# Sharing the low parts of the first refilled expert weights between VectorE and GpSimd

### Which function is being tuned?

```python
router_logits = x @ gate_w
scores = sigmoid(router_logits)
_, selected = top_k(scores + expert_bias, 2)
top_scores = take_along_axis(scores, selected, 1)
top_scores = top_scores / (top_scores.sum(-1, keepdims=True) + 1e-20)
shared = silu(x @ shared_gate_w) * (x @ shared_up_w) @ shared_down_w
comb = zeros((T, 16)).at[arange(T)[:, None], selected].add(top_scores)
for e in range(16):
    g, u = split(x @ experts_gate_up[e], 2, axis=-1)
    routed = routed + comb[:, e:e + 1] * (silu(g) * u @ experts_down[e])
out = x + shared + routed
```

### What does the change do?

DVE makes the low part of unit 4 (slot 0, the first refilled one), after the gated product of unit 2. Pool waits for that, makes the one of unit 5, waits until DVE has made the low part of unit 4's down weight, and then makes those of units 6 and 7. Its loop starts one round later, and the wait for the router is gone.

```diff
@@ gpsimd
-            pool.wait_ge(route_step, ROUTER_STEPS)
-            with pool.Fori(1, E // RING) as i:
+            pool.wait_ge(gu_ready, RING + 1)
+            split_expert(1, 1)
+            pool.wait_ge(dn_ready, RING + 1)
+            for s in range(2, RING):
+                split_expert(1, s)
+            with pool.Fori(2, E // RING) as i:
                 for s in range(RING):
                     split_expert(i, s)
             split_expert(E // RING, 0)
@@ vector
             def unit(i, s, dn_on):
                 m = RING * i + s
                 gated(m, s)
+                if isinstance(m, int) and m == RING - 2:
+
+                    dve.wait_ge(gu_hi_ready, RING + 1)
+                    dve.wait_ge(gu_ready, RING)
+                    dve.tensor_tensor(gu_lo[:, 0], ring_gu[:, 0].rearrange("p k f -> p (k f)"),
+                                      gu_hi[:, 0].bitcast(F32), ALU.subtract).then_inc(gu_ready, 1)
                 if isinstance(m, int) and m == RING - 1:
```

### What did one profiled run look like?

One profiled execution on the slowest core, in us unless ns is written; L12 is line 12 of the kernel. 1 busy time (PEld: TensorE's weight loads), 2 busy tenths in 40 slices (PEclk: granted clock), 3 DMA queues, 4 the chain that ended last, 5 costly groups with the idle time before them and its releaser, 6 DMA issues.

```text
span 342.0 us, 6828 instructions
## 1 busy us (share of the span) xinstructions
PE 330.5 (97%) x2231; PEld 298.0 (87%) x2231; DVE 270.2 (79%) x466; ACT 228.5 (67%) x409; POOL 218.3 (64%) x135
## 2 busy tenths in 40 slices
PE   6999989999999999999999999999999999999995
PEld 5888868898999999999999989899987897799994
DVE  2686898897988989889889889676549736489996
ACT  3799559657687777777777675992256675266761
POOL 3676709978699599499588686853325873127540
PEclk9999999999999999999999999999999999999999
DMA  6810389587886895885875976994042045005530
GB/s 178 277 33 26 91 193 207 155 193 170 204 196 136 203 205 127 208 201 128 203 177 117 205 176 171 217 283 156 2 152 96 0 155 154 3 0 142 173 101 32
DMA packets 32565, 49.98 MB, mean 146 GB/s; under 512 B 5536, under 2 KB 23072, under 8 KB 32544
## 3 DMA queue, kind: packets, MB, share of 16 engines
q1 hardware_dynamic: 32544, 49.72, 57.8%
HBM read 20.08 MB, written 0.26 MB: 59 GB/s over the span
## 4 chain that ended last, share of the span: by engine, by line
PE 74%; SPq 6%; DVE 6%; POOL 3%; DMA 3%; ACT 3%; issue 3%; DVEq 0%; ACTq 0%; POOLq 0%
PE bank L583 11%; PE bank L584 10%; PE bank L585 10%; PE pair L583 9%; PE pair L584 9%; PE pair L585 9%; SPq L284 6%; POOL pT L453 2%; PE bank L981 2%; DMA ctx_raw<-in_ctx_dram 2%; PE bank L1011 2%; PE pair L933 1%; DMA pT<-blocks 1%; DVE blocks L1666 1%; PE bank L974 1%
## 5 line engine op out<-in xcount | busy, mean ns | idle before, releaser
L453 POOL TENSOR_TENSOR pT<-pT,pT_hi 128x1024 fp32r<-128x1024 f32 x54 | 129.5, 2419 | 42.2 <-ACT pT_hi L1270 42.0
L1260 ACT ACTIVATE probs<-probs,lowest 128x2048 f32<-128x2048 f32 x32 | 64.4, 2014 | 24.5 <-DVE lowest L1655 24.4
L1270 ACT ACTIVATE pT_hi<-pT 128x1024 fp32r<-128x1024 f32 x56 | 57.6, 1054 | 14.1 <-DMA pT<-ctx_raw 9.5
L583 PE MATMUL bank<-pT_hi,ctx_lo 128*128 128x256 f32 x224 | 64.2, 287 | 0.2 <-POOL pT L453 0.2
L584 PE MATMUL bank<-pT,ctx_hi 128*128 128x256 f32 x224 | 64.1, 286 | 0.0
L585 PE MATMUL bank<-pT_hi,ctx_hi 128*128 128x256 f32 x224 | 63.5, 284 | 0.0
L583 PE MATMUL pair<-ctxT_hi,qk_lo 128*128 128x512 f32 x128 | 52.1, 407 | 1.3 <-DVE lowest L1655 1.3
L585 PE MATMUL pair<-ctxT_hi,qk_hi 128*128 128x512 f32 x128 | 50.1, 391 | 0.0
L584 PE MATMUL pair<-ctxT_lo,qk_hi 128*128 128x512 f32 x128 | 50.1, 391 | 0.0
L1655 DVE CUSTOM_DVE_ANT_0 probs<-pair,mask_bias,lowest 128x1024 f32<-128x1024 f32 x32 | 41.0, 1281 | 10.6 <-PE pair L585 9.6
L453 POOL TENSOR_TENSOR ctx_lo<-ctx_raw,ctx_hi 128x512 fp32r<-128x512 f32 (+1 forms) x19 | 31.4, 1666 | 23.3 <-DVE route L2045 8.5
(11 more groups left out here) (281 smaller groups left out, 786.7 us busy)
## 6 DMA issues: line engine op xcount, KB each, us to landing
pT<-blocks SPq DMA_DIRECT2D x112, 128.0 KB, 2.3
pT<-ctx_raw SPq DMA_DIRECT2D x112, 128.0 KB, 2.3
ctx_raw<-ffn_experts_gate_up_dram SPq DMA_DIRECT2D x16, 256.0 KB, 2.7
wq<-in_L_xattn_Wq_dram SPq DMA_DIRECT2D x8, 256.0 KB, 2.7
ctx_raw<-in_ctx_dram SPq DMA_DIRECT2D x8, 256.0 KB, 7.0
wo<-in_L_xattn_Wo_dram SPq DMA_DIRECT2D x8, 256.0 KB, 3.0
blocks<-in_L_attn_w_dense_dram SPq DMA_DIRECT2D x4, 512.0 KB, 4.7
ctx_raw<-_L_ffn_experts_down_dram SPq DMA_DIRECT2D x16, 128.0 KB, 2.2
```

The lines of the kernel that those rows point to most:

```text
L453: pool.tensor_tensor(dst, src, hi.bitcast(F32), ALU.subtract).then_inc(ready, 1)
L583: pe.matmul(dst, w[1], x[0], start=start, stop=False)
L1260: act.activation(probs[:, j], probs[:, j], ACT.Exp, bias=lowest[:, p, j, 1:2], scale=-1.0, accum_out=den[:, p, j:j + 1]).then_inc(exps, 1)
L1270: act.activation(hi_slot(c), chunk(p, c).bitcast(F32), ACT.Copy).then_inc(pT_hi_ready, 1)
```

### How fast was the old version?

| | |
|---|---|
| three runs | 343.22, 344.45, 344.06 us; median 344.06 us |
| profiled execution | 343.81 us, span 342.0 us |
| PE busy | 330.5 us (97%) |
| DVE busy | 270.2 us (79%) |
| ACT busy | 228.5 us (67%) |
| POOL busy | 218.3 us (64%) |
| granted TensorE clock | 0.999 over the span |
| chain that ended last | PE 74%, DMA issue queue 6%, DVE 6%, POOL 3% |

### Did it help?

Run time stayed within half a per cent, down by 0.32%.

The changed kernel took 342.60 us (median of 9 runs, 342.06 to 343.38) against 343.53 us for the kernel before in 9 runs. The ratio is 0.9968, with a 95% interval of 0.9956 to 0.9981. On 343.53 us that is 1.10 us, and by the interval 0.65 to 1.51 us; the two medians themselves lie 0.93 us apart.

What follows compares the result with a forecast made beforehand. TensorE was taken to set the time in the experts, with only two waits to win. Both waits and their slow restarts, about 0.9 us, less 0.1 us left, gave 0.8 us: 344.06 to 343.25 us, range 342.6 to 343.9 us.

Steps and rivals of the forecast that it cites:

- the bound of 0.3%: Whole kernel: limit between same and faster; the forecast gain of 0.24% lay just under it (faster 0.30, same 0.64).
- The first wait: Experts: TensorE's 0.3 us wait for GpSimd's first refilled low part goes; VectorE has it about 306.95 us, not 307.45.
- The price of 0.65 us: Experts, unit 4: the time the prediction gave a VectorE low part of 512 columns.
- The rival: Experts: GpSimd or its wait slows VectorE's new operation; TensorE waits 1.5 us more for the addition, 345.2 us; slower 0.06.
- The second wait: Experts: TensorE's 0.4 us wait for VectorE's residual addition shrinks to 0.1 us, as unit 4's down low part runs faster.

### Why was the prediction right in its first term and wrong in the rest?

The forecast was 343.25 us, a gain of 0.8 us, called within 0.3% with a chance of 0.64. Measured was 342.60 us, a ratio of 0.9968 (0.9956 to 0.9981), some 1.1 us (0.65 to 1.51 us). That is a gain clear of noise, about as large as the bound of 0.3%. The forecast was counted from 344.06 us, the median of three runs; nine runs gave 343.53 us. The gain of 0.8 us lies within the measured interval, but two of the terms behind it failed in opposite directions: the experts' part gave 0.51 us and not 0.8 us, and the part behind it, put at nothing, gave an estimated 0.3 us. That these add up to 0.8 us again is luck.

**The first wait: right.** TensorE was to stop waiting 0.3 us for GpSimd's first refilled low part, since VectorE makes it in 0.65 us in its idle time. VectorE took 0.68 us, and the gate and up product of unit 4 came 0.46 us earlier, counted from the first gate and up product (7.53 and not 7.99 us). The forecast had 0.39 us for it (0.29 us idle and 0.10 us for the slow first matmul). This wait is the main part of what the change wins inside the experts. With VectorE's part alone, without GpSimd's pause, the kernel was ahead by 0.43 us at unit 8's gate and up product, and its time 0.11% lower (-0.01 to 0.23%), a gain that the timing alone does not show. The price of 0.65 us came from operations with one input in PSUM. The new one has both in SBUF, and took 0.68 us while GpSimd waited for it. The rival, that GpSimd slows this operation and TensorE waits 1.5 us more, did not come.

**The second wait: the mechanism was right, its end was missed.** The step was that the pause of GpSimd lets VectorE make unit 4's down low part in 0.41 us and not 1.52 us, so that the addition comes in time, with 0.1 us of waiting left, and that GpSimd's later low parts, ready well ahead of their use, cost nothing. The low part did take 0.41 us and TensorE did not wait there; by that point 1.03 us was won, more than the forecast's 0.8 us. But GpSimd's two put-off operations and its next one then ran in a row, 4.22 us, and met unit 5's down low part. It took 1.53 us, and TensorE waited 0.36 us idle, some 0.5 us in all, one unit later. So the second wait was moved and not removed: of 1.03 us, 0.51 us was left at unit 8's gate and up product. With the pause alone, and GpSimd still making unit 4's low part, the same came by itself (0.41 us, then 1.52 us, a wait of 0.35 us one unit later, time 0.05% lower, -0.06 to 0.15%). With a second pause of GpSimd, until unit 5's down low part was made, that part took 0.42 us, and the collision moved once more, to the low part of the gated product (1.54 us) and a wait of 0.37 us.

What delays VectorE is GpSimd's operation in flight. The same subtraction of 256 columns took 0.41 us with GpSimd resting and 1.51 to 1.54 us where it began near the start of one of GpSimd's back-to-back operations, 1.3 to 1.4 us each, and the slow place moved with GpSimd's operations. Subtractions of that size that began later in one took less: 0.58, 0.72, 0.88 and 1.01 us in the kernel before. A subtraction of a single column took 1.17 us when it met one. VectorE's operations with one input in PSUM were not slowed: the gated product took 0.42 us and the addition of 512 columns 0.68 us while GpSimd was busy. The Trainium skill says this on the page SBUF — State Buffer, in Who interferes with whom: a VectorE instruction with two SBUF inputs contends with a GpSimd instruction that reads SBUF; the lock on the ports that the two share is exclusive, and the order of issue decides which of them blocks. The traces agree, with 0.41 against 1.52 us.

**The term that was not in the sum: the tail.** The prediction carried the gain from the experts unchanged to the end. The trace gives 0.51 us there, less than the 0.65 us at which the timing's interval begins. The rest seems to lie in part behind the last matmul. Counted from its start, the span ended 3.99 us later after the change and 4.53 us before. In all seven traces it was 3.96 to 4.09 us in the four kernels with one more VectorE instruction, and 4.15 to 4.53 us in the three without it, of which 4.15 and 4.53 us are two traces of one kernel. The kernel before with only a one-column VectorE instruction added, whose result nothing uses, kept both waits and its 38.05 us from the first gate and up product to the last matmul, and was still faster by 0.15% (0.03 to 0.27%), about 0.5 us. So some 0.3 us of the change's gain, an estimate by the means of the traces (4.32 - 4.03 us), goes with one more instruction in VectorE's stream and not with the work that it does. The timings do not separate the two gains: the kernel with VectorE's part alone should have both, some 0.7 us, and gained 0.38 us (-0.03 to 0.79 us).

Why the tail shortens stays open. The last two additions start closer together, 0.40 and not 0.55 us, but the last one starts no earlier: 1.26 to 1.38 us after the last matmul's start with the instruction, 1.25 to 1.35 us without it. The difference lies behind it, where the output's DMA lands after 1.8 us (median) instead of 2.0 to 2.2 us. In steps of 0.1 us, the output's packets ran over 1.0 us in each of the four traces and over 1.2 to 1.5 us in the three. One packet of the DMA queue that the profile calls instruction came 0.7 us ahead of the first of them in the four, and within 0.2 us of it in the three. That the two transfers collide there is a guess that no run shows.

The main cause, then, is the wait for GpSimd's first low part, now made on VectorE: 0.46 us of a net 0.51 us in the experts; the shorter tail adds about 0.3 us by estimate. The sum of 0.8 us lies within the measured 0.65 to 1.51 us; the 0.3 us up to its middle was not traced, and two executions of the same kernel differed by as much (0.33 us) from the first gate and up product to the last matmul.

### What carries over to other kernels?

When VectorE and GpSimd both subtract SBUF tensors, moving one operation to VectorE's idle time wins what it takes off the path, but a pause of GpSimd only pays if its put-off work then falls where VectorE has none; follow the put-off operations to the next VectorE operation they meet. Count places in a trace from an instruction ahead of the change, since two traces of one kernel began the experts 0.55 us apart. For gains of a tenth of a per cent, try the kernel before with an instruction of the same kind whose result nothing uses: part of the gain may come from its mere presence.

### What did the runs show of the hardware that was not expected?

A VectorE subtraction of one column took 1.17 us beside GpSimd, where its two-tensor operations of 32 columns took 0.18 to 0.20 us with GpSimd at rest. Two rows of the kernel with only that instruction added show it:

```profile
305.63 5.66 POOL L454 TENSOR_TENSOR ctx_lo<-ctx_raw,ctx_hi 128x512 fp32r<-128x512 f32 x4 [8.53 <-DVE route L2046]
305.76 1.17 DVE L2064 TENSOR_TENSOR column<-rden 128x1 f32<-128x1 f32 x1
```

It began 0.13 us after GpSimd's first operation, and GpSimd's four operations took 1.4 us each. And in the traces with one more VectorE instruction in the middle of the experts, the last 4 us of the kernel were shorter by about 0.3 us, and the output's packets ran over 1.0 us and not 1.2 to 1.5 us; why is open.
